# GpSimd's clears and products of the last stage, each behind a given stage of VectorE

## The chip, the cores and the metric

One Trainium2 chip, eight cores, each with its own TensorE (PE), VectorE (DVE), ScalarE (ACT), GpSimd (POOL) and SyncE (SP). The eight cores run the same program on different rows and do not talk to each other. The metric is the device time of one launch in microseconds, that of the slowest core. Lower is better.

## The reference, cut to what matters

Two transformer-like layers in float32. Layer 0 adds causal softmax attention with 8 heads and a small channel mixer to its input. Layer 1, on the last half of each core's rows, adds a gated delta rule (a recurrence over time) and a feed-forward network with binarised weights:

```python
x = L0_attn_tokens                       # (4, 1024, 128)
xn = _layernorm(x)
x = x + attention(xn)[0] + channel_mixer(xn)
xn = _layernorm(x)
x = x + delta_rule(xn) + ffn(xn)

def delta_rule(x):                       # D = 128, H = 4, HD = 32
    q_in, k_in, v_in = split(x @ W_in)
    ctrl = x @ W_ctrl + b_ctrl           # alpha_in (4), beta_in (4), og_in (128)
    q = l2norm(dwconv_silu(q_in, w_q)); k = l2norm(dwconv_silu(k_in, w_k))
    v = dwconv_silu(v_in, w_v)
    alpha = sigmoid(alpha_in) * 0.98 + 0.01
    beta, og, ramp = sigmoid(beta_in), sigmoid(og_in), sigmoid(ramp_logit)
    def step(state, inp):
        old = einsum('bhvk,bhk->bhv', state, kt)
        state = a4 * (state - b4 * outer(old, kt)) + b4 * outer(vt, kt)
        read = rmsnorm(einsum('bhvk,bhk->bhv', state, qt))
        out = ot * (read @ W_out + b_out) * ramp
        return state, out
```

## The kernel before

Each core holds 1024 rows in eight tiles of 128. A long first part computes layer 0's attention tile by tile. Layer 1's recurrence is done in chunks: its 1024 rows are two halves of four tiles, called s = 0 and s = 1. Of half 0 most is done beside the attention. The last stage, `after_attention` on each engine, begins when the eighth tile's attention has been added to X (semaphore `x1_done`), and does the rest of half 0 together with all of half 1. It is written out by hand, one list of calls for each engine, and the order in these lists is the order of execution. Semaphores alone tie the engines together. `S(name)` is a semaphore (several steps can share one, and `count` works out which value a step stands for).

In half 1 the work goes as follows. VectorE works out row moments (`row_moments`, L1645 to L1654), normalises the rows (`f_xn`), TensorE turns them and convolves the keys (`l_conv(1)`, L1184, eight matmuls), VectorE clamps the result (`l_clamp(1)`, which signals `conv1_done`) and the control rows (`f_control`, L1826). ScalarE forms the sigmoids. VectorE sums the squares of the keys and refines their inverse root in three small steps (`refine`: L1876, L1878, L1880), which scale the keys. TensorE multiplies keys by keys, and VectorE's `f_kk` writes the masked product Lc (`Lc_ready`). Then a triangular system is solved on VectorE: `solve_start` gathers Lc into Dc (L2055, L2057) and turns it into Lt (`Lt_ready`), `solve_rows` does 15 rows, each a product "terms" (L2067) and a sum (L2071), and `solve_turn` turns the result into Dt (`Dt_ready`), spreads it into Tc in two masked products (L2085, L2086) and turns that into Zc (`Z_ready`). Between the later rows VectorE adds 16 state sums of half 0 (`b_state`, L1988), each of which waits for a matmul of TensorE (L1374), which in turn waits for the sum before it. TensorE's `b_y(1, ...)` waits for Zc.

GpSimd's own list in this stage: clear the state St (L672), the diagonal decays of half 0 (`decay_diagonal(0, 0)`, tile decI), the gates (`last_gates`: tiles gam_b, laG, laX, gam_b again), the lower left of Lc (`merge_below`, tile Bm), the scaled keys and values (`last_keys`: bD, Rv, Kd, laG, Rv, ogr), the decays of half 1 (decI again), the bias (`gated_bias`: tile sq, twice) and the scaled queries (`last_queries`). All products go through the helper `tt`, so all have the line L551. Each waits for what it reads: Bm for `Lc_ready`, the second gam_b for ScalarE's gam, laX for nothing beyond what laG waited for.

Of the kernel before, what the change touches and what calls it, by code (L numbers as in the profile page):

```python
# [6 lines left out]
ALU = mybir.AluOpType  # L7
# [15 lines left out]
def build(nc, A, out):  # L23
    N, D = A["L0_attn_tokens"].shape
    H, _, E = A["L0_attn_wq"].shape
    NT = N // P
    TILES = NT
# [10 lines left out]
    H1 = 4  # L38
# [13 lines left out]
    with ExitStack() as ctx:  # L52
        def sb(name, shape, dt=F32):
            return ctx.enter_context(nc.sbuf_tensor(name, shape, dt))
# [58 lines left out]
        def count(name, s):  # L113
            _, steps = shared.get(name, (name, [name]))
            assert name not in (first_only if s else last_only)
            earlier = sum(len([x for x in steps if x not in (first_only if half else last_only)]) for half in range(s))
            now = [x for x in steps if x not in (first_only if s else last_only)]
            return earlier + now.index(name) + 1


        def S(name):
            name = shared.get(name, (name,))[0]
            if name not in sems:
                sems[name] = ctx.enter_context(nc.semaphore(name))
            return sems[name]
# [66 lines left out]
        la = la_wide[:, 0:GH].rearrange("p (g h) -> p g h", g=CH)  # L192
        ogr = sb("ogr", [P, CH, D])
        laG = sb("laG", [P, GH, SUB])
        laX = sb("laX", [P, CH, D])
        ones = sb("ones", [P, SUB])
# [280 lines left out]
        def _(g):  # L477
# [67 lines left out]
            def clear(buffer, tiles):  # L545
                g.wait_ge(S("scores_done"), tiles * ROW)
                g.memset(buffer, 0.0).then_inc(S("back_zero"), 1)


            def tt(out, a, b, op, done=None):  # L550
                ins = g.tensor_tensor(out, a, b, op)  # L551
                if done:
                    ins.then_inc(S(done), 1)


            def over(ap, shape, at):
                return ap.unsqueeze(at).to_broadcast(shape)

            G3 = [P, GH, SUB]
            G4 = [P, CH, H1, SUB]  # L560
# [13 lines left out]
            def last_gates(s):  # L574
                g.wait_ge(S("sg_ready"), count("sg_ready", s))
                tt(gam_b[:, :, :].rearrange("p (g h) j -> p g h j", g=CH), over(sg[:, :, H1:2 * H1], G4, 3),
                   below.unsqueeze(1).unsqueeze(1).to_broadcast(G4), ALU.mult, "bm_ready")
                g.wait_ge(S("la_ready"), count("la_ready", s))
                tt(laG[:, :, :], over(la.rearrange("p g h -> p (g h)"), G3, 2), over(below, G3, 1), ALU.mult, "laG_ready")
                tt(laX[:, :, :].rearrange("p g (h e) -> p g h e", h=H1), over(la, G4, 3),  # L580
                   ones[:, :].unsqueeze(1).unsqueeze(1).to_broadcast(G4), ALU.mult, "laX_ready")
                g.wait_ge(S("gam_ready"), count("gam_ready", s))
                g.wait_ge(S("bm_ready"), count("bm_ready", s))
                tt(gam_b[:, :, :], gam_b[:, :, :], gam[:, :, :], ALU.mult, "gam_b_ready")


            def last_keys(s, p):
                bt = sg[:, :, H1:2 * H1]
                g.wait_ge(S("dec_ready"), count("dec_ready", s))
                tt(bD[:, :].rearrange("p (g h) -> p g h", g=CH), bt, dec[:, p, 0:16].rearrange("p (g h) -> p g h", g=CH), ALU.mult, "bD_ready")  # L590
                g.wait_ge(S("kn_ready"), count("kn_ready", s))
                g.wait_ge(S("bD_ready"), count("bD_ready", s))
                kn = qk_n[:, 1, :, :].rearrange("p g (h e) -> p (g h) e", h=H1)
                tt(Rv[:, p, :, SUB:], kn, over(bD[:, :], G3, 2), ALU.mult)
                tt(Kd[:, p, :, :], kn, over(dec[:, p, 16:32], G3, 2), ALU.mult, "Kd_ready")
                tt(gam_m[:, :, :], gam[:, :, :], over(upto_c, G3, 1), ALU.mult, "gam_m_ready")
                g.wait_ge(S("tok2_copied"), count("tok2_copied", s))
                R4 = Rv[:, p, :, :].rearrange("p (g h) j -> p g h j", g=CH)
                tt(R4[:, :, :, 0:SUB], tok[:, 2, :, :].rearrange("p g (h e) -> p g h e", h=H1), over(bt, G4, 3), ALU.mult, "Rv_ready")
                tt(ogr[:, :, :], sg[:, :, 2 * H1:], over(ramp[:, :], [P, CH, D], 1), ALU.mult, "ogr_ready")  # L600


            def last_queries(s, p):
                g.wait_ge(S("qn_ready"), count("qn_ready", s))
                qn = qk_n[:, 0, :, :].rearrange("p g (h e) -> p (g h) e", h=H1)
                tt(Qd[:, :, :], qn, over(dec[:, p, 0:16], G3, 2), ALU.mult, "Qd_ready")
# [38 lines left out]
            def merge_below(s, p):  # L645
                g.wait_ge(S("Lc_ready"), count("Lc_ready", s))
                tt(Bm[:, :, :], Lc[:, p, :, :], over(lower_left, G3, 1), ALU.mult, "Bm_ready")


            def decay_diagonal(s, p):  # L650
                if s:
                    g.wait_ge(S("At_ready"), s)
                tt(decI[:, :, :, :], dec[:, p, 32:48].rearrange("p (g q) -> p q g", g=CH).unsqueeze(3).to_broadcast([P, NB, CH, SUB]),
                   eye.unsqueeze(1).unsqueeze(1).to_broadcast([P, NB, CH, SUB]), ALU.mult, "decI_ready")


            def gated_bias(s, p):
                g.wait_ge(S("ogr_ready"), count("ogr_ready", s))
                tt(sq[:, p, :, :], ogr[:, :, :], over(b_out_sb[:, :], [P, CH, D], 1), ALU.mult, "gated_bias")
                g.wait_ge(S("gated_bias"), count("gated_bias", s))  # L660
                tt(sq[:, p, :, :], sq[:, p, :, :], over(b2row[:, :], [P, CH, D], 1), ALU.add, "bias_ready")
# [7 lines left out]
            merge_below(0, 0)  # L669
            clear(Ax, 8)  # L670
            g.wait_ge(S("x1_done"), TILES)
            g.memset(St[:, :, :], 0.0).then_inc(S("back_zero"), 1)  # L672
            decay_diagonal(0, 0)
            last_gates(1)
            merge_below(1, 1)
            last_keys(1, 1)
            decay_diagonal(1, 1)
            gated_bias(1, 1)
            last_queries(1, 1)

# [345 lines left out]
        def _(pe):  # L1026
# [350 lines left out]
            def b_ms(s, g, blocks=range(NB)):  # L1377
                wait_small(s, "MoT_ready", "acc_ready")
                last = g * NB + blocks[-1] if s else CH * NB
                if last:  # L1380
                    wait(s, f"St{last}_ready")
                if g >= 2:
                    wait(0, "rd_ready")
                wait(1, "Ov_ready")
                for q in blocks:
                    for h in range(H1):
                        r, c = slice(h * E1, (h + 1) * E1), slice(q * SUB, (q + 1) * SUB)
                        ins = pe.matmul(bank(4 + h)[c, g * SUB:(g + 1) * SUB], MoT[r, g, c], St[r, state_before(s, g * NB + q), :],
                                        start=True, stop=True)
                if blocks[-1] == NB - 1 and (s, g + 1) in [(r, last) for r, _, last in READS]:  # L1390
                    ins.then_inc(S("MS_done"), 1)
# [940 lines left out]
```

## Time and profile before

| | us |
|---|---|
| median of 3 runs | 343.03 (342.25 to 343.34) |
| profiled execution | 342.76 |
| its span, slowest core (core 2) | 340.6 |
| spans of all cores | 337.4 to 340.6 |
| last stage, from the last `x1_done` (232.07) to the end | 108.5 |
| GpSimd busy in the whole span | 67.8 |

The profile is of core 2, the slowest. Times in a row are microseconds from the span's start, durations marked ns are nanoseconds. The granted clock of TensorE (PEclk) is a share of its full 2.4 GHz: 1.00 is 2.4 GHz, 0.50 is 1.2 GHz.

### The profile page before, as it was taken

What the parts mean: (1) busy time and instruction counts of PE and PEld (TensorE: products, weight loads), DVE (VectorE), ACT (ScalarE), POOL (GpSimd) and SP (SyncE); (2) the same over time, 40 slices, a digit from 0 to 9 for tenths busy, and PEclk for the clock granted to TensorE, in tenths of its full rate; (3) what the DMA queues carried; (4) which work ended last, traced back from release to release, by engine and by line L of the source; (5) the groups of instructions that cost most, each with busy time, mean ns of one, the idle gap of its engine ahead of it and who ended that gap; (6) DMA issues with size and microseconds to landing.
All of it is one profiled execution on the core that took longest, in us unless ns stands there. A gap on an engine that the chain in (4) does not pass through costs nothing.

```text
span 340.6 us, 6585 instructions; the slowest of 8 cores (337.4 to 340.6 us)
## 1 busy us (share of the span) xinstructions
PE 271.2 (80%) x2599; PEld 189.8 (56%) x2599; DVE 205.7 (60%) x467; ACT 135.5 (40%) x314; POOL 67.8 (20%) x70
## 2 busy tenths in 40 slices
PE   0398879979499999899999999761987968887852
PEld 0245555455355476575776777551574834877831
DVE  2525544664835466577884669968467779452443
ACT  1223431524335364657844455341153362334010
POOL 2200120001972000055513000501051181010000
PEclk9999765959969999999999999977696989997965
DMA  5841000000000000000000000000000000000001
GB/s 120 183 122 64 2 1 0 2 0 0 2 0 0 2 1 3 2 0 2 0 2 3 3 2 3 0 2 0 0 0 4 1 2 0 2 2 2 2 2 31
DMA packets 9549, 4.83 MB, mean 14 GB/s; under 512 B 5168, under 2 KB 9136, under 8 KB 9520
## 3 DMA queue, kind: packets, MB, share of 16 engines
q1 hardware_dynamic: 9520, 4.42, 5.2%
q8 instruction: 21, 0.34, 0.4%
q14 instruction: 8, 0.07, 0.1%
HBM read 4.15 MB, written 0.26 MB: 13 GB/s over the span
## 4 chain that ended last, share of the span: by engine, by line
PE 61%; DVE 22%; ACT 10%; issue 4%; DMA 1%; POOL 0%; SPq 0%; DVEq 0%; ACTq 0%
PE ps_all L1562 10%; PE ps_all L1542 10%; PE ps_all L1525 9%; PE ps_all L1130 5%; PE ps_all L1300 4%; DVE terms L2067 2%; PE ps_all L1596 2%; PE ps_all L1184 2%; PE ps_all L1374 2%; ACT PT L989 2%; DVE nb L2177 2%; PE ps_all L1580 2%; ACT ce L774 2%; DVE gsb L2160 2%; DVE Tt L2071 2%
## 5 line engine op out<-in xcount | busy, mean ns | idle before, releaser
L2177 DVE TENSOR_REDUCE nb<-ps_all 128x1 f32<-128x128 f32 (+7 forms) x64 | 45.3, 750 | 22.6 <-PE ps_all L1549 22.4
L1562 PE MATMUL ps_all<-PT,V 128*64 128x128 f32 x576 | 40.5, 286 | 9.6 <-ACT PT L989 9.4
L1525 PE MATMUL ps_all<-ident,Pbuf 128*128 128x128 f32 x288 | 47.4, 295 | 0.9 <-ACT Pbuf L998 0.9
L2049 DVE COPY PT<-ps_all 128x384 f32<-128x384 f32 (+3 forms) x48 | 25.2, 554 | 37.8 <-PE ps_all L1525 37.4
L998 ACT ACTIVATE Pbuf<-ps_all,nb 128x128 f32<-128x128 f32 (+7 forms) x64 | 46.8, 743 | 1.2 <-DVE nb L2177 1.2
L989 ACT ACTIVATE PT<-ps_all 128x384 f32<-128x384 f32 (+3 forms) x48 | 21.9, 489 | 57.7 <-PE ps_all L1525 57.5
L1562 PEld LDWEIGHTS ps_all<-PT,V 128*64 128x64 f32 x576 | 32.8, 142 | 16.7 <-issue 15.7
L1542 PE MATMUL ps_all<-K,Qp 64*128 64x512 f32 (+3 forms) x192 | 41.6, 539 | 0.1
L1525 PEld LDWEIGHTS ps_all<-ident,Pbuf 128*128 128x128 f32 x288 | 33.6, 149 | 7.6 <-issue 4.6
L1542 PEld LDWEIGHTS ps_all<-K,Qp 64*128 64x128 f32 x192 | 16.7, 195 | 16.5 <-issue 15.4
L1184 PE MATMUL ps_all<-x1T_last,taps 128*128 128x512 f32 x24 | 16.3, 820 | 2.3 <-DVE Lc L1932 0.9
L774 ACT ACTIVATE ce<-ce 128x512 f32<-128x512 f32 x15 | 9.5, 631 | 16.9 <-DVE ce L1855 16.6
L1374 PEld LDWEIGHTS ps_all<-St,Qp 128*128 128x128 f32 x64 | 10.5, 199 | 9.7 <-DVE St L1988 6.1
L1988 DVE TENSOR_TENSOR St<-ps_all,Bc 128x32 f32<-128x32 f32 x32 | 6.0, 188 | 16.1 <-PE ps_all L1374 15.9
L1580 PE MATMUL ps_all<-ident,gsb 128*128 128x128 f32 x32 | 6.8, 349 | 11.1 <-DVE gsb L2160 11.1
L1006 ACT ACTIVATE Rn<-ps_all 128x512 f32<-128x512 f32 x8 | 4.8, 598 | 26.5 <-PE ps_all L1580 26.5
L2067 DVE TENSOR_TENSOR terms<-Tt,Lt 128x2 f32<-128x2 f32 (+14 forms) x30 | 14.7, 492 | 0.6
L1374 PE MATMUL ps_all<-St,Qp 128*128 128x32 f32 x64 | 12.0, 271 | 3.8 <-DVE St L1988 2.9
L510 POOL TENSOR_TENSOR ce<-cy 128x512 f32<-128x512 f32 x2 | 2.1, 1040 | 57.1 <-ACT cy L709 57.1
L998 ACT ACTIVATION_READ_ACCUMULATOR Pbuf<-ps_all,nb 128x1 f32 x64 | 13.4, 210 | 0.0
L2041 DVE COPY K<-ps_all 128x512 f32<-128x512 f32 x8 | 5.5, 691 | 12.3 <-PE ps_all L1130 12.3
L1549 PEld LDWEIGHTS ps_all<-causal,identb 128*128 128x128 bf16 x64 | 3.7, 98 | 15.8 <-issue 15.3
(259 smaller groups left out, 480.1 us busy)
## 6 DMA issues: line engine op xcount, KB each, us to landing
taps<-taps_dram SPq DMA_DIRECT2D x1, 768.0 KB, 4.6
X<-in_L_attn_tokens_dram SPq DMA_DIRECT2D x2, 256.0 KB, 3.9
hT<-in_L_ffn_w_dram SPq DMA_DIRECT2D x2, 256.0 KB, 5.7
kqT<-in_L_attn_wv_dram SPq DMA_DIRECT2D x1, 256.0 KB, 4.7
wq_sb<-in_L_attn_wq_dram SPq DMA_DIRECT2D x1, 256.0 KB, 4.8
wk_sb<-in_L_attn_wk_dram SPq DMA_DIRECT2D x1, 256.0 KB, 6.1
wo_sb<-in_L_attn_wo_dram SPq DMA_DIRECT2D x1, 256.0 KB, 6.6
Tt<-unit_dram SPq DMA_DIRECT2D x1, 256.0 KB, 8.6
```

Source lines behind the costliest of these rows:

```text
L774: ins = act.activation(out, src, func, **kw)
L989: act.activation(turned_weights(p, 1)[:, first * P:last * P], turn_bank(part)[:, 0:(last - first) * P], ACT.Copy).then_inc(S("PTb_copied"), 1)
L998: act.activation(weights_of(p, hh)[:, 0:W], heads_banks(p, hh)[:, 0:W], ACT.Exp, bias=nb[:, u:u + 1], accum_out=rs[:, u:u + 1]).then_inc(S ...
L1130: pe.matmul(bank(at + c), weights[:, 2 * pair:2 * pair + 2, :].rearrange("p h e -> p (h e)"), TT[:, half * HALF:(half + 1) * HALF], start= ...
L1184: ins = pe.matmul(bank(qkv_bank(1, i)), taps[:, i, k, :], x1T_last[:, k:k + CH * P], start=(k == 0), stop=(k == 3))
L1374: pe.matmul(state_bank(s), Ax[:, n % NB, n // NB, :], St[:, state_before(s, n), :], start=True, stop=True).then_inc(S(f"AS{n}_done"), 1)
L1525: ins = pe.transpose(turn_bank(part)[:, (j - first) * P:(j - first + 1) * P], weights_of(p, hh)[:, j * P:(j + 1) * P], ident[:, :])
L1542: pe.matmul(heads_banks(p, hh)[:, c * 512:c * 512 + w], Qp[r, tile, pair, :], K[r, pair, c * 512:c * 512 + w], start=True, stop=False)
L1562: ins = pe.matmul(bank(5)[64 * hh:64 * hh + 64, pair * P:(pair + 1) * P], V[:, j, (2 * pair + hh) * E:(2 * pair + hh + 1) * E], turned_wei ...
L2049: v.tensor_copy(turned_weights(p, 0)[:, first * P:last * P], turn_bank(part)[:, 0:(last - first) * P]).then_inc(S("PTa_copied"), 1)
L2067: v.tensor_tensor(part, Tt[:, 0:i, :, 0:i].rearrange("p c b j -> p b c j"), Lt[:, 0:i, :, i].rearrange("p j b -> p b j").unsqueeze(2).to_b ...
L2177: v.tensor_reduce(nb[:, u:u + 1], heads_banks(p, hh)[:, 0:W], AX.X, ALU.max, negate=True).then_inc(S("max_ready"), 1)
```

## The change

GpSimd's list of the last stage gets three waits on stages of VectorE, and two products are put elsewhere:
- The clear of St, and with it the first decI, waits for `conv1_done` too.
- laX is formed after the second gam_b, not before it.
- Bm waits for `Lt_ready` as well as `Lc_ready`.
- decI of half 1, ogr and the two sq products wait for `Dt_ready`, with decI now ahead of ogr.

```diff
@@ last_gates
                 tt(laG[:, :, :], over(la.rearrange("p g h -> p (g h)"), G3, 2), over(below, G3, 1), ALU.mult, "laG_ready")
-                tt(laX[:, :, :].rearrange("p g (h e) -> p g h e", h=H1), over(la, G4, 3),
-                   ones[:, :].unsqueeze(1).unsqueeze(1).to_broadcast(G4), ALU.mult, "laX_ready")
                 g.wait_ge(S("gam_ready"), count("gam_ready", s))
                 g.wait_ge(S("bm_ready"), count("bm_ready", s))
                 tt(gam_b[:, :, :], gam_b[:, :, :], gam[:, :, :], ALU.mult, "gam_b_ready")
+                tt(laX[:, :, :].rearrange("p g (h e) -> p g h e", h=H1), over(la, G4, 3),
+                   ones[:, :].unsqueeze(1).unsqueeze(1).to_broadcast(G4), ALU.mult, "laX_ready")
@@ last_keys
                 tt(R4[:, :, :, 0:SUB], tok[:, 2, :, :].rearrange("p g (h e) -> p g h e", h=H1), over(bt, G4, 3), ALU.mult, "Rv_ready")
+
+            def last_out_gates(s):
                 tt(ogr[:, :, :], sg[:, :, 2 * H1:], over(ramp[:, :], [P, CH, D], 1), ALU.mult, "ogr_ready")
@@ the list of calls
             g.wait_ge(S("x1_done"), TILES)
+            g.wait_ge(S("conv1_done"), count("conv1_done", 1))
             g.memset(St[:, :, :], 0.0).then_inc(S("back_zero"), 1)
             decay_diagonal(0, 0)
             last_gates(1)
+            g.wait_ge(S("Lt_ready"), count("Lt_ready", 1))
             merge_below(1, 1)
             last_keys(1, 1)
+            g.wait_ge(S("Dt_ready"), count("Dt_ready", 1))
             decay_diagonal(1, 1)
+            last_out_gates(1)
             gated_bias(1, 1)
             last_queries(1, 1)
```

GpSimd at the start of the last stage, before (the names in brackets are the semaphores waited for; `conv` stands for `conv1_done`, `solve` for `Lt_ready` and `Dt_ready`, `sigmoid` for the gates of ScalarE):

```order
L672 MEMSET St 128x544 [waits x1_done]
L551 TENSOR_TENSOR decI<-dec,masks 128x512
L551 TENSOR_TENSOR gam_b<-sg,masks 128x512 [waits sigmoid]
L551 TENSOR_TENSOR laG<-la_wide,masks 128x512 [waits la_ready]
L551 TENSOR_TENSOR laX<-la_wide,ones 128x512
L551 TENSOR_TENSOR gam_b<-gam_b,gam 128x512 [waits betas_ready,gam_ready]
L551 TENSOR_TENSOR Bm<-Lc,masks 128x512 [waits Lc_ready]
```

The same place in the changed kernel:

```order
L676 MEMSET St 128x544 [waits conv,x1_done]
L551 TENSOR_TENSOR decI<-dec,masks 128x512
L551 TENSOR_TENSOR gam_b<-sg,masks 128x512 [waits sigmoid]
L551 TENSOR_TENSOR laG<-la_wide,masks 128x512 [waits la_ready]
L551 TENSOR_TENSOR gam_b<-gam_b,gam 128x512 [waits betas_ready,gam_ready]
L551 TENSOR_TENSOR laX<-la_wide,ones 128x512
L551 TENSOR_TENSOR Bm<-Lc,masks 128x512 [waits Lc_ready,solve]
```

St and Bm have one more wait each, and laX has changed places with the second gam_b. Further on in GpSimd's list, from the last product of `last_keys`, before:

```order
L551 TENSOR_TENSOR Rv<-tok,sg 128x16x32 [waits tok_copied]
L551 TENSOR_TENSOR ogr<-sg,ramp 128x512
L551 TENSOR_TENSOR decI<-dec,masks 128x512 [waits At_ready]
L551 TENSOR_TENSOR sq<-ogr,b_out 128x512 [waits betas_ready]
L551 TENSOR_TENSOR sq<-sq,b2row 128x512 [waits gated_bias]
```

and in the changed kernel:

```order
L551 TENSOR_TENSOR Rv<-tok,sg 128x16x32 [waits tok_copied]
L551 TENSOR_TENSOR decI<-dec,masks 128x512 [waits At_ready,solve]
L551 TENSOR_TENSOR ogr<-sg,ramp 128x512
L551 TENSOR_TENSOR sq<-ogr,b_out 128x512 [waits betas_ready]
L551 TENSOR_TENSOR sq<-sq,b2row 128x512 [waits gated_bias]
```

decI has moved ahead of ogr, and its new wait holds all four. The lists of the other engines are the same in both kernels.

## Rows read from the trace of the kernel before

**Rows 1.** The page: busy time by engine; the chain that ended last, by engine.

```profile
PE 271.2 (80%) x2599; PEld 189.8 (56%) x2599; DVE 205.7 (60%) x467; ACT 135.5 (40%) x314; POOL 67.8 (20%) x70
...
PE 61%; DVE 22%; ACT 10%; issue 4%; DMA 1%; POOL 0%; SPq 0%; DVEq 0%; ACTq 0%
```

**Rows 2.** Chain of waits of the last stage: start, us on the chain, what.

```profile
233.03 0.99 DVE mean L1649
...
253.71 1.14 DVE rt L1876
```

**Rows 3.** Timeline, VectorE: start, duration, line, operation, out<-in, forms, count, idle before.

```profile
232.72 0.17 DVE L1645 TENSOR_TENSOR mean<-stats 128x4 f32<-128x4 f32 x1
...
232.99 1.03 DVE L1649 TENSOR_SCALAR mean<-mean 128x4 f32<-128x4 f32 x1
...
253.71 1.12 DVE L1876 TENSOR_TENSOR rt<-rn 128x16 f32<-128x16 f32 x1
254.87 0.17 DVE L1878 SCALAR_TENSOR_TENSOR rt<-rt,ss 128x16 f32<-128x16 f32 x1
...
259.72 1.54 DVE L2055 TENSOR_SCALAR Dc<-Lc,masks 128x256 f32<-128x256 f32 x1
...
280.24 1.23 DVE L2067 TENSOR_TENSOR terms<-Tt,Lt 128x392 f32<-128x392 f32 x1
...
284.94 0.45 DVE L2085 TENSOR_SCALAR Tc<-Dt,masks 128x256 f32<-128x256 f32 x1
```

**Rows 4.** Timeline, GpSimd, of the same stage.

```profile
232.93 1.07 POOL L551 TENSOR_TENSOR decI<-dec,masks 128x512 f32<-128x512 f32 x1
...
251.59 1.05 POOL L551 TENSOR_TENSOR laX<-la_wide,ones 128x512 f32<-128x512 f32 x1
253.53 1.27 POOL L551 TENSOR_TENSOR gam_b<-gam_b,gam 128x512 f32<-128x512 f32 x1 [0.89 <-ACT gam L774]
259.77 1.26 POOL L551 TENSOR_TENSOR Bm<-Lc,masks 128x512 f32<-128x512 f32 x1 [4.97 <-DVE Lc L1932]
...
279.51 1.26 POOL L551 TENSOR_TENSOR sq<-ogr,b_out 128x512 f32<-128x512 f32 x1
280.85 1.75 POOL L551 TENSOR_TENSOR sq<-sq,b2row 128x512 f32<-128x512 f32 x1
```

**Rows 5.** Single lines (ns min/median/max, first and last start); one row of half 0's timeline.

```profile
L2055 DVE TENSOR_SCALAR Dc<-Lc,masks x2: 423/982/1541, 204.5 to 259.7; 128x256 f32<-128x256 f32 x2
...
L1837 DVE SCALAR_TENSOR_TENSOR cy<-qkv_in,conv_w,cy x3: 739/743/1236, 150.7 to 154.6; 128x512 f32<-128x512 f32 x3
...
228.98 0.84 DVE L2067 TENSOR_TENSOR terms<-Tt,Lt 128x392 f32<-128x392 f32 x1
```

**Rows 6.** Stretches: length, PE, PEld, DVE, ACT, POOL busy, PEclk, DMA; last row core 4.

```profile
240.19:243.60 3.41, 3.41 (x5) 1.35 (x4) 0.29 (x1) 0.00 (x0) 0.00 (x0) 0.50 0.00 0
...
277.73:281.14 3.41, 3.41 (x6) 1.86 (x7) 1.20 (x3) 1.17 (x2) 3.33 (x4) 0.50 0.00 0
...
284.56:287.97 3.41, 2.49 (x12) 1.18 (x10) 3.28 (x9) 0.00 (x0) 0.00 (x0) 1.00 0.00 0
...
274.65:278.06 3.41, 2.81 (x5) 1.26 (x5) 3.10 (x6) 1.95 (x3) 2.25 (x2) 0.50 0.00 0
```

**Rows 7.** Timeline, TensorE; the second row is core 4's.

```profile
238.56 6.17 PE L1184 MATMUL ps_all<-x1T_last,taps 128*128 128x512 f32 x8 [0.69 <-ACT x1T_last L774]
...
234.24 5.17 PE L1184 MATMUL ps_all<-x1T_last,taps 128*128 128x512 f32 x8 [0.69 <-ACT x1T_last L774]
...
277.69 2.08 PE L1210 MATMUL ps_all<-x1T_last,w1T 128*128 128x512 f32 x2 [2.02 <-ACT hT L774]
...
283.37 0.30 PE L1374 MATMUL ps_all<-St,Qp 128*128 128x32 f32 x2
...
286.62 0.41 PE L1374 MATMUL ps_all<-St,Qp 128*128 128x32 f32 x2 [0.92 <-DVE St L1988]
286.86 1.10 PE L1184 MATMUL ps_all<-x1T_last,taps 128*128 128x512 f32 x2
```

## Prediction, made before the changed kernel was run

> **What bounds the kernel now.** I read the page first. GpSimd is busy for 20% of the span [rows 1], and the chain of waits gives it 0%: TensorE holds 61% and VectorE 22% of that chain. So nobody waits for a GpSimd result, and moving GpSimd's work can matter only through what it does to others while it runs. The chain of waits through the last stage, read in order of time, shows where: it runs through VectorE instructions that are far too long for their size. "mean", a product over 4 numbers per partition, stands there with 0.99 us, "rt", over 16 numbers, with 1.14 [rows 2].
>
> The two timelines, laid side by side, say why. Each stretched VectorE instruction [rows 3] lies over a GpSimd product [rows 4] and ends just after it:
> - L1649 starts 0.06 after decI and takes 1.03 us; the row above it, of the same size, takes 0.17. Excess 0.86.
> - rt (L1876) starts 0.18 after gam_b and takes 1.12, where the next, as small, takes 0.17. Excess 0.95.
> - Dc (L2055) starts 0.05 *before* Bm, and takes 1.54. The same line of the first half, with no GpSimd work beside it, takes 0.42 [rows 5]. Excess 1.12.
> - the row products "terms" at 280.24 take 1.23; the same size in the first half takes 0.84 [rows 5]. Excess 0.39, the rest of the first sq product.
>
> So a whole GpSimd product holds such a VectorE instruction back, until about 0.14 us before the product's end (decI ends at 234.00, "mean" has 0.17 left from 233.85). The other direction is there too: the second sq product takes 1.75, the first, of equal size, 1.26 [rows 4], since "terms" runs ahead of it.
>
> The Trainium skill has this as a rule ("SBUF — State Buffer", section "Who interferes with whom"): VectorE instructions with two SBUF inputs, or in a two-port mode, share a port pair with GpSimd, and whichever starts first holds it for its whole instruction while the other blocks. The trace agrees on the blocking. On "first" it does not: Dc started 0.05 us before Bm and lost, and its shortest and longest durations, 423 and 1541 ns, are these two cases [rows 5]. What the sum would be by that rule is the first rival.
>
> **The change part by part.** Durations are from the profiled execution, 342.76 us, of which 340.6 is the span and 2.16 lies around it; the median of the runs is 343.03, 0.27 above. I make the sum against 342.76. Times are kept in the clock of the trace of before.
>
> *1. St and the first decI behind conv1_done.* Removed from under "mean": 0.86 us, all on the chain, since DVE, ScalarE and DVE again follow each other there up to the eight tap matmuls of L1184. Those start 0.86 earlier. But they run at a granted clock of 0.50 (1.2 GHz), which is still 0.50 in 240.19 to 243.60 [rows 6]. If the clock rises when it did, 0.86 us at half the speed is worth 0.43. Bounds: 0.86, if the rise moves along; 1.43, if it comes earlier as on core 4, where the same eight matmuls took 5.17 us against 6.17 on the core shown [rows 7]. I take 0.43, as the seven other cores are near the row shown. What the wait brings: decI (1.07) now runs after the clamp of the convolution, over the clamp of the control rows (L1826). That may hold it for up to 0.9, but ScalarE needs it only after three sigmoid steps, so I charge 0.1. **Sum so far: -0.33.**
>
> *2. laX behind gam_b.* gam_b itself starts when ScalarE has gam, so it keeps its place. Now laX (1.05 [rows 4]) follows it without a gap. VectorE has three small instructions in that place: L1876, L1878, L1880, each with two SBUF inputs. Before, one of them waits once, for gam_b, and the last ends at about 255.25 (254.87 + 0.17 + 0.04 + 0.17). Now laX starts at 254.75, 0.12 ahead of L1878, and lets go at 254.75 + 0.05 + 1.05 - 0.14 = 255.71; one or two small ones still follow: 255.85 to 256.1. That costs 0.6 to 0.85. It rests on L1878 being held too. Its own kind of instruction was: L1837, the same operation over 512 numbers, took 1236 ns beside a GpSimd product and 743 without [rows 5]. The other end is a gain of 0.95, should rt slip ahead of gam_b (0.28 us of copy that laX held up before is gone) and the next two not wait. I take 0.7, as the keys, their transposes and Lc all follow with no slack. **Sum: +0.37 at Lc.**
>
> *3. Bm behind Lt_ready.* Dc loses its 1.12. But Lt_ready also releases VectorE's next two-input instruction, the first "terms". That is the meeting of Dc and Bm over again: one signal, VectorE 0.03 to 0.05 ahead, Bm for 1.26. Between a gain of 1.12 (terms unhurt) and 0 (terms held as Dc was) the nearest row is Dc, so 0; two short instructions slipping through would give 0.4. Bm ends earlier with respect to the rows that need it. **Sum: +0.37.**
>
> *4. decI, ogr and the two sq products behind Dt_ready.* Taken from under the terms of 280.24 and the next ones: 0.39 and some more, but the state product of 283.37 [rows 7] ends at 283.67 whatever VectorE does, so Dt can come only some 0.3 earlier. The +0.37 is halved on the way by the slow stretch 277.73 to 281.14 [rows 6]: +0.2. Dt_ready: -0.1.
> Then the new price. Dt_ready releases Tc (L2085) and decI together. Tc is the same operation as Dc, of the same size, by a column of the same mask. So Tc waits as Dc did: 1.07 - 0.14 = 0.93. Behind Tc stands a second Tc (L2086), behind decI stands ogr, as large as the first sq (1.26), now waiting while Tc runs. At a boundary the one who waits has come in so far (rt between gam_b and the next product), so ogr goes next and the second Tc waits 1.26 - 0.14 = 1.12. Bounds 0 and 2.05; I take 2.05, as both meetings have their row in Dc. Behind Tc wait the transpose Z, the state sum and through them TensorE. **Sum at the state product of 286.62: +1.95.**
>
> *5. TensorE's clock.* Before the state product of 286.62 TensorE idles 0.92 us for VectorE [rows 7], and the clock stays at 1.00 (2.4 GHz). The gap now is 0.92 + 1.95 = 2.9. The nearest row is the gap of 2.02 before 277.69, after which the clock is 0.50 in 277.73 to 281.14, against 1.00 in 284.56 to 287.97 [rows 6]. A pair of 512-column matmuls takes 2.08 us there and 1.10 at full clock [rows 7], so of some 3 us of solid TensorE work in such a stretch 47% is lost: 1.4. Ends: 0 (it does not fall) and 3 (it stays low for twice as long). **Sum: +3.35**, carried to the end, since the rest of the chain is TensorE's. 342.76 + 3.35 = **346.1**.
>
> Queued behind the held products on GpSimd is only Qd, whose own input, the query rows, comes long after them; b_bias, which reads sq, stands behind seven more state sums on VectorE. On both I charge nothing.
>
> **The rivals.**
> *VectorE goes first where both are released together* (the page's rule, since VectorE starts 0.05 earlier in the rows). For: it is first in time. Against: Dc. Then Bm lets the first terms pass (-0.4, which the slow stretch halves), the first Tc passes, and decI comes in between the two Tc: 0.93. Working: -0.1 - 0.2 + 0.93 = +0.6 at the state product, and no fall of the clock: 343.4. Two waits stand ahead of decI now; if they delay it by 0.1, this case comes about too.
> *Faster: the small ones are not held.* It decides at rt: if rt starts before gam_b (0.10 earlier in my count, against 0.18 later now) and the next two pass, 0.95 goes; with 0.43 from "mean" and 0.4 from Bm that is 1.8, and 0.3 more at terms, if both Tc pass. Half of 0.4 is lost again: 342.76 - 1.9 = 340.9. Against it stand Dc and L1837.
> *One turn only:* decI comes in before Tc, ogr does not. +0.8 at the state product, gap 1.7, clock falls: 342.76 + 0.8 + 1.4 = 345.0.
> *The clock stays low for longer*, as on core 4, where it was 0.50 in 274.65 to 278.06 too, the second such stretch in a row [rows 6]: 346.1 + half of 3.4 = 347.8.
>
> **How the numbers follow.** Forecast 346.1: 0.43. One turn 345.0: 0.15. Longer low clock 347.8: 0.10. VectorE first, 343.4: 0.20. Faster, 340.9: 0.12. A run of this kernel can be told from no change by about 0.3%, 1.03 us. So slower is 0.43 + 0.15 + 0.10 = 0.68, the same 0.20, faster 0.12. The range leaves out the faster case and what lies beyond the longest: from 342.9, the first rival less 0.5 for its unknown first part, to 348.0.
>
> **What would show it.** "mean" at 0.17 instead of 1.03 shows step 1. L1878 or L1880 at about 1 us shows step 2; all three at 0.17 the faster case. The first terms at over 1 us shows step 3. L2085 at about 1.4 and L2086 at about 1.5 show step 4; L2085 at 0.45 would overturn it. A TensorE gap of near 3 us before the state products and a clock of 0.50 behind it show step 5. The forecast is wrong if GpSimd, released by the same signal, comes after VectorE.

## The result, and the profile after

| | before | after |
|---|---|---|
| six runs of each, median (us) | 343.14 (342.25 to 343.48) | 350.94 (345.01 to 371.08) |
| ratio, 95% interval | | 1.0135 (1.0101 to 1.0169) |
| profiled execution (us) | 342.76 | 349.76 |
| its span on the slowest core | 340.6 (core 2) | 347.7 (core 7) |
| spans of all cores | 337.4 to 340.6 | 341.6 to 347.7 |

Medians, here and below, are of all runs, whereas ratios leave out every run more than 1.5% above the fastest of its kernel (here 352.11 and 352.22, in which a single core took 350, and 371.08, in which cores 0 to 3 ran at a clock of 0.77 to 0.78), so the ratio lies below that of the medians. Put on the profiled execution of before it gives 342.76 x 1.0135 = 347.4 us. The forecast was 346.1, slower, in a range of 342.9 to 348.0; the profiled execution itself, whose rows are read below, took 349.76.

The line numbers of VectorE and TensorE are 7 higher than before. Its page has, as [rows 1] before, the busy time and the chain by engine, and also TensorE's clock in 40 slices:

```profile
PE 276.5 (80%) x2599; PEld 193.9 (56%) x2599; DVE 208.6 (60%) x467; ACT 135.9 (39%) x314; POOL 67.3 (19%) x70
...
PEclk9999956969879999999999999885978985898855
...
PE 65%; DVE 20%; ACT 9%; issue 4%; DMA 1%; POOL 0%; SPq 0%; DVEq 0%; ACTq 0%
```

TensorE is busy for 5.3 us longer with the same 2599 matmuls: part of the loss is speed, not waiting. VectorE's timeline on core 7, against [rows 3]:

```profile
232.18 0.17 DVE L1656 TENSOR_SCALAR mean<-mean 128x4 f32<-128x4 f32 x1
...
245.21 1.16 DVE L1833 TENSOR_SCALAR ctl<-ctl 128x544 f32<-128x544 f32 x1
...
252.50 0.18 DVE L1883 TENSOR_TENSOR rt<-rn 128x16 f32<-128x16 f32 x1
252.71 1.18 DVE L1885 SCALAR_TENSOR_TENSOR rt<-rt,ss 128x16 f32<-128x16 f32 x1
253.93 0.97 DVE L1887 SCALAR_TENSOR_TENSOR rn<-rt,rn 128x16 f32<-128x16 f32 x1
...
259.36 0.43 DVE L2062 TENSOR_SCALAR Dc<-Lc,masks 128x256 f32<-128x256 f32 x1
...
261.27 0.16 DVE L2074 TENSOR_TENSOR terms<-Tt,Lt 128x2 f32<-128x2 f32 x1
...
261.66 0.95 DVE L2074 TENSOR_TENSOR terms<-Tt,Lt 128x8 f32<-128x8 f32 x1
...
283.96 1.35 DVE L2092 TENSOR_SCALAR Tc<-Dt,masks 128x256 f32<-128x256 f32 x1
285.23 1.44 DVE L2093 TENSOR_SCALAR Tc<-Dt,masks 128x256 f32<-128x256 f32 x1
...
287.42 2.08 DVE L2103 COPY Tx<-Tc 32x512 f32<-32x512 f32 x2
```

GpSimd's timeline, against [rows 4]:

```profile
252.59 1.27 POOL L551 TENSOR_TENSOR gam_b<-gam_b,gam 128x512 f32<-128x512 f32 x1 [1.89 <-ACT gam L781]
253.82 1.04 POOL L551 TENSOR_TENSOR laX<-la_wide,ones 128x512 f32<-128x512 f32 x1
261.31 1.26 POOL L551 TENSOR_TENSOR Bm<-Lc,masks 128x512 f32<-128x512 f32 x1 [6.45 <-DVE Lt L2067]
...
284.00 1.07 POOL L551 TENSOR_TENSOR decI<-dec,masks 128x512 f32<-128x512 f32 x1 [7.66 <-DVE Dt L2089]
285.03 1.41 POOL L551 TENSOR_TENSOR ogr<-sg,ramp 128x512 f32<-128x512 f32 x1
286.52 1.29 POOL L551 TENSOR_TENSOR sq<-ogr,b_out 128x512 f32<-128x512 f32 x1
287.88 1.33 POOL L551 TENSOR_TENSOR sq<-sq,b2row 128x512 f32<-128x512 f32 x1
```

Read side by side, the old holds are gone ("mean" 1.03 to 0.17, Dc 1.54 to 0.43), and new ones stand elsewhere: decI now holds the clamp of the control rows (L1833, 0.44 before); one wait at rt became two, at the next two instructions; the second row product waits for Bm; the two Tc wait for decI and ogr; and the first two copies into Tx, 0.82 together where nothing runs beside them (experiment 2 below), wait for the two sq products. Dt_ready released VectorE 0.04 us ahead of GpSimd, and VectorE waited all the same.

TensorE behind the two Tc, against [rows 7]; after the "..." core 4 instead of core 7:

```profile
287.55 0.64 PE L1381 MATMUL ps_all<-St,Qp 128*128 128x32 f32 x2 [2.52 <-DVE St L1995]
288.00 2.05 PE L1191 MATMUL ps_all<-x1T_last,taps 128*128 128x512 f32 x2
...
290.20 3.60 PE L1307 MATMUL ps_all<-Zc,Bx 128*128 128x128 f32 x16
...
294.04 3.60 PE L1307 MATMUL ps_all<-Zc,Bx 128*128 128x128 f32 x16
...
288.23 3.60 PE L1307 MATMUL ps_all<-Zc,Bx 128*128 128x128 f32 x16
...
292.07 1.97 PE L1307 MATMUL ps_all<-Zc,Bx 128*128 128x128 f32 x16
```

The idle time has grown from 0.92 to 2.52 us. Behind it everything TensorE does takes nearly twice as long, up to the second output product `b_y` (L1307) on core 7, up to the first on core 4. The stretches say why: length, busy time of each engine, then the granted clock, ahead of DMA share and GB/s (three of core 7, the last of core 4):

```profile
287.50:290.10 2.60, 2.55 (x6) 1.28 (x6) 2.54 (x4) 0.00 (x0) 1.64 (x2) 0.50 0.00 0
290.10:294.00 3.90, 3.90 (x20) 3.90 (x20) 1.26 (x4) 2.05 (x4) 0.00 (x0) 0.50 0.00 0
294.00:297.80 3.80, 3.80 (x20) 3.80 (x19) 0.81 (x2) 0.34 (x2) 0.00 (x0) 0.52 0.00 0
...
292.00:294.10 2.10, 2.10 (x20) 2.10 (x19) 0.81 (x2) 0.27 (x2) 0.00 (x0) 0.97 0.00 0
```

The stage as a table, from the timelines: start of each step in microseconds after the last `x1_done` of that core.

| step | before, core 2 | after, core 7 | after, core 4 |
|---|---|---|---|
| clamp of the keys | 12.70 | 12.42 | 12.26 |
| keys scaled (qk_n) | 23.21 | 23.68 | 23.52 |
| maps of half 0 (`b_maps`, L1973 before) | 40.20 | 40.33 | 40.18 |
| first Tc | 52.87 | 52.71 | 52.54 |
| state product behind the idle time | 54.55 | 56.30 | 56.13 |
| first output product | 55.87 | 58.95 | 58.78 |
| maps of half 1 | 78.51 | 85.01 | 82.78 |
| last sum into res | 105.86 | 113.77 | 109.51 |

Cores 0 to 3 and 7 look like core 7 (+7.9 us), cores 4 to 6 like core 4 (+3.7). On core 7 the change is worth -0.2 up to Dt, at the two Tc it loses 1.9, and the larger part of what follows is clock.

### The profile page after: what moved, and what is told of

It reads as the page before. It is cut to its first block, busy times and chain, and to the rows that moved or that the text cites. A ratio compares the mean times of both kernels' runs of the same rounds, so it can differ in the third digit from the quotient of the medians.

```text
span 347.7 us, 6588 instructions; the slowest of 8 cores (341.6 to 347.7 us)
## 1 busy us (share of the span) xinstructions
PE 276.5 (80%) x2599; PEld 193.9 (56%) x2599; DVE 208.6 (60%) x467; ACT 135.9 (39%) x314; POOL 67.3 (19%) x70
## 4 chain that ended last, share of the span: by engine, by line
PE 65%; DVE 20%; ACT 9%; issue 4%; DMA 1%; POOL 0%; SPq 0%; DVEq 0%; ACTq 0%
PE ps_all L1569 9%; PE ps_all L1549 9%; PE ps_all L1532 8%; PE ps_all L1307 6%; PE ps_all L1137 5%; PE ps_all L1191 4%; PE ps_all L1381 2%; PE ps_all L1603 2%; ACT PT L996 2%; DVE nb L2184 2%; DVE gsb L2167 2%; PE ps_all L1556 2%; PE ps_all L1587 2%; PE ps_all L1089 1%; DMA X<-in_L_attn_tokens_dram 1%
## 5 line engine op out<-in xcount | busy, mean ns | idle before, releaser
L1191 PE MATMUL ps_all<-x1T_last,taps 128*128 128x512 f32 x24 | 17.7, 884 | 2.3 <-DVE Lc L1939 0.9
L1381 PEld LDWEIGHTS ps_all<-St,Qp 128*128 128x128 f32 x64 | 12.1, 229 | 12.3 <-DVE St L1995 8.2
L1381 PE MATMUL ps_all<-St,Qp 128*128 128x32 f32 x64 | 13.5, 297 | 5.6 <-DVE St L1995 4.5
L1587 PE MATMUL ps_all<-ident,gsb 128*128 128x128 f32 x32 | 5.8, 308 | 11.1 <-DVE gsb L2167 11.1
```

Source lines behind the costliest of these rows:

```text
L1191: ins = pe.matmul(bank(qkv_bank(1, i)), taps[:, i, k, :], x1T_last[:, k:k + CH * P], start=(k == 0), stop=(k == 3))
L1381: pe.matmul(state_bank(s), Ax[:, n % NB, n // NB, :], St[:, state_before(s, n), :], start=True, stop=True).then_inc(S(f"AS{n}_done"), 1)
```

## The experiments

Theory: GpSimd's products hold VectorE at the two Tc, TensorE idles, and its clock falls. Rivals: the later laX is what costs; the late place of the products as such; the clock falls for other reasons. Ratios are against the kernel before on the same chip; 0.001 is 0.34 us.

**1. The last part alone.**

```diff
+            g.wait_ge(S("Dt_ready"), count("Dt_ready", 1))
             decay_diagonal(1, 1)
+            last_out_gates(1)
```

> The kernel before with one part of the change alone: decI(1), ogr and sq of half 1 wait for the Tx product's transposes (Dt_ready), the other three parts are left out. Theory (VectorE's two products that make Tx, Tc1 and Tc2, run against decI and ogr, take 1.35 and 1.44 us as in the changed kernel instead of some .45, and the late state then costs a stretch of low TensorE clock): Tc1 and Tc2 of 1.3 to 1.5 us, about 2 us more ahead of the state product, and a time of 346 to 349 us, so nearly all of what the change costs or a little more. Rival one (the later laX, with rt2 and rn behind it on VectorE, is what costs): no more than 344.5 us, within .4% of before. Rival two (all of the slower TensorE comes from where the parts fall together): 344 to 345.5 us, with Tc1 and Tc2 long but the clock back at full by the second output product.

Measured: 347.53 us, ratio 1.0156 (1.0121 to 1.0191): as much as the whole change, so laX is not the cause. One core of this kernel, core 3, shows the hold without the fall of the clock:

```profile
284.05 0.41 PE L1379 MATMUL ps_all<-St,Qp 128*128 128x32 f32 x2 [1.42 <-DVE St L1993]
...
286.25 0.41 PE L1379 MATMUL ps_all<-St,Qp 128*128 128x32 f32 x2 [0.85 <-DVE St L1993]
286.50 1.95 PE L1305 MATMUL ps_all<-Zc,Bx 128*128 128x128 f32 x16
```

Its second Tc ends as late as elsewhere, but the tap matmuls ahead ran at the low clock and ended later, so TensorE idled for 1.42 us, not 2.52, and the output products took 1.95. Core 4 of the kernel before has the same timing ahead of Tc; against it the maps of half 1 come 2.7 us later (80.89 against 78.20), against 4.3 and 6.5 on the other cores. Of it 0.85 us are a second idle time, behind the stretched copies into Tx.

**2. The change without the last part** (the three other edits stay).

> The changed kernel without its last part: the state's clearing and decI(0) behind conv1_done, laX behind gam_b, Bm behind Lt_ready, but decI(1), ogr and sq where they were before. Theory: the mean is .17 us, rt2 and rn wait as in the changed kernel (+.4 us on q and k), Dc is .43 instead of 1.54 and the terms keep one wait of some .9; Tc1 and Tc2 stay near .45; 342.5 to 343.5 us, within .3% of before. Rival one (laX costs): 344.5 us or more with rt2 and rn as late as in the changed kernel. Rival two (the falls of the clock come from the earlier start of the convolution too): 344 to 345.5 us with the long x product of the second half at .5 for longer than before.

Measured: 341.77 us, ratio 0.9985 (0.9971 to 0.9999). Both Tc are back at 0.44 and 0.43, the copies at 0.82, rt2 and rn still at 1.18 and 0.97. The stage ends at 105.36 to 105.54 on all cores, 0.4 earlier than before on most. So three of the four edits together are a small gain, and the fourth is the whole loss.

**3. TensorE kept busy in the idle time.**

```diff
                 for k in range(4):
                     l_conv(0, (k,))
+                    if k == 2:
+                        wait(1, "tok2_copied")
+                        for _ in range(3):
+                            pe.matmul(bank(5), taps[:, 0, 0, :], x1T_last[:, 0:CH * P], start=True, stop=True)
```

> The changed kernel with three more matmuls of 128 x 512 on TensorE, into a PSUM bank that nothing reads, where TensorE stood idle for 2.52 us ahead of the state product; nothing of the result is touched. The three take 3 times .55 us at the full clock, so the idle time falls to some .9 us, as in the kernel before. Theory (about 2 us of the cost are VectorE's wait, the rest is TensorE's clock after the idle stretch): the state product comes as late as in the changed kernel, but the two products for the output are 1.95 us each instead of 3.60 and the time is 344.5 to 346 us, 2 to 4 us below the changed kernel's. Rival (the clock stays low for another reason, or the added matmuls only delay what follows): no better than the changed kernel, 347.5 us or more.

TensorE of core 2 (the first row holds the added matmuls, each counted twice):

```profile
283.84 2.73 PE L1467 MATMUL ps_all<-x1T_last,taps 128*128 128x512 f32 x6
...
288.99 1.95 PE L1307 MATMUL ps_all<-Zc,Bx 128*128 128x128 f32 x16
291.00 1.95 PE L1307 MATMUL ps_all<-Zc,Bx 128*128 128x128 f32 x16
```

Measured: 346.05 us, ratio 1.0108 (1.0079 to 1.0137). VectorE waits as in the changed kernel (Tc 1.36 and 1.45), yet all eight cores have both output products at 1.95: the clock fell because TensorE idled, and matmuls whose result nobody reads keep it up (granted clock 1.00 in 283.00 to 286.00 and in 288.99 to 292.95). They took 2.73 us, not the 1.65 expected, and fill the whole idle time: since the profile counts each of these matmuls twice, a row of 1.10 us with x2 is one matmul and not a pair, and the eight of `l_conv(1)` are four in the kernel. The maps of half 1 come at 81.1 on seven cores, 3.9 us ahead of the changed kernel's cores 0 to 3 and 7 and 1.7 ahead of its cores 4 to 6. But from the maps to the last sum it takes 28.8 us on all cores, where before has 27.35 on most: the gain is partly lost again, and the time is just above the 344.5 to 346 of the theory.

**4. Writes without reads.**

```diff
-            decay_diagonal(1, 1)
-            last_out_gates(1)
+            g.wait_ge(S("At_ready"), 1)
+            g.memset(decI[:, :, :, :], 0.0).then_inc(S("decI_ready"), 1)
+            g.memset(ogr[:, :, :], 0.0).then_inc(S("ogr_ready"), 1)
```

> The changed kernel where decI(1) and ogr are no longer products but are cleared by two memsets at the same place behind the same wait, so that GpSimd writes there and reads nothing; the diagonal decays and the output gates of half 1 are left out by that. Theory (it is two-operand reads of GpSimd and VectorE at one time that hold VectorE): Tc1 and Tc2 of .4 to .5 us, the state product about 2 us earlier than in the changed kernel, the clock as before, 342.5 to 344 us. Rival (the place is bad in itself: whatever stands there writes into SBUF beside VectorE, or its result is late for At and the output): Tc1 or Tc2 above 1 us, or short but the output as late as in the changed kernel, 346 us or more.

VectorE and GpSimd of core 1:

```profile
282.90 0.69 DVE L2093 TENSOR_SCALAR Tc<-Dt,masks 128x256 f32<-128x256 f32 x1
283.52 0.69 DVE L2094 TENSOR_SCALAR Tc<-Dt,masks 128x256 f32<-128x256 f32 x1
...
284.95 2.14 DVE L2104 COPY Tx<-Tc 32x512 f32<-32x512 f32 x2
...
282.93 0.52 POOL L684 MEMSET decI<- 128x512 f32 x1 [7.71 <-DVE Dt L2090]
283.39 0.67 POOL L685 MEMSET ogr<- 128x512 f32 x1
284.14 1.27 POOL L551 TENSOR_TENSOR sq<-ogr,b_out 128x512 f32<-128x512 f32 x1
285.48 1.32 POOL L551 TENSOR_TENSOR sq<-sq,b2row 128x512 f32<-128x512 f32 x1
```

Measured: 343.29 us, ratio 1.0007 (0.9989 to 1.0025). The ratio is that of six runs at 342.0 to 343.3. The other five took 348.3 to 349.6, with one to three cores at spans of 345.5 to 347.6; no trace of such a run was kept, so that memsets in this place cost nothing is shown for the six alone. In those the time is as the theory had it, the mechanism is not: a memset stretches each Tc too, by 0.25 us on seven cores. On core 0 the first Tc took 1.16 us with both memsets beside it, the second 1.50, but beside the first sq product, which does read. The first two copies into Tx, beside the sq products, take 2.14 us on the seven cores, about as in the changed kernel. So it is not reads alone. The Trainium skill ("SBUF — State Buffer", section "Who interferes with whom") has a VectorE instruction with two SBUF inputs contend only with GpSimd instructions that read SBUF. If Tc's column of a mask counts as the second input, these rows speak against that; the same section lets tensor_scalar, and copies, contend for the whole pair in a two-port mode, which would fit Tc, the copies into Tx and the clamp of the control rows, but no run here shows their mode. Without a hold Tc does 256 numbers per partition in 0.44 us, that clamp 544 in the same time, so they may not share one. On the seven cores TensorE idles for at most 1.11 us, and the output products stay at 1.95.

**5 to 7. Each other part alone.** Edit 5 is the wait on conv1_done, 6 the order of laX and gam_b, 7 the wait on Lt_ready, each in the kernel before.

> The kernel before with the wait on conv1_done ahead of the state's clearing and decI(0) alone. Theory: the mean of the last tile is .17 us instead of 1.03, the tap matmuls start .86 us earlier, but at the low clock end only some .3 us earlier, so the first clamp ce1 comes .3 to .35 us earlier and the time falls by .2 to .4 us (ratio .9988 to .9994). Rival one (the whole .86 us comes through): ratio .9975. Rival two (decI beside the clamp and the control products takes it back): ratio 1.000 or more, with ce1 earlier but q and k as late as before.

> The kernel before with laX behind gam_b in half 1 alone. Theory: rt goes from 1.12 to .17 us, but rt2 and rn, held by gam_b and laX, from .17 each to 1.18 and .97, so q and k come some .85 us later, and Lc with them; the time rises by .4 to .9 us (ratio 1.001 to 1.0026). Rival one (the order of the two products doesn't matter, two products hold VectorE for the same sum): q and k within .1 us of before, ratio 1.000. Rival two (TensorE's transposes wait longer and the clock falls): over 2 us, ratio above 1.006.

> The kernel before with Bm of half 1 behind Lt_ready alone. Theory: Dc is .43 us instead of 1.54 and the second of the small terms .95 instead of .17, so the solve's first rows come .3 us earlier and the time falls by 0 to .4 us (ratio .9988 to 1.000). Rival one (the hold only moves): first or second terms longer by 1.1 us, ratio 1.000. Rival two (the later Bx, which waits for Bm on ScalarE, delays the exponentials of the third clamp): ratio 1.001 or more.

Measured: ratios 1.0019 (1.0008 to 1.0030), 1.0058 (1.0046 to 1.0070) and 1.0005 (0.9996 to 1.0013). The instructions named in the theories behave as expected; the times of edits 5 and 6 do not.
- Edit 5: the clamp comes at 12.27, 0.43 earlier, the maps of half 1 0.15 earlier (78.35), and then the time to the last sum is 28.6 us instead of 27.35. The expected -0.3 became +0.65. The second rival named such a ratio, but for another reason: q and k come 0.25 earlier here, not as late as before.
- Edit 6: q and k are 0.6 later (23.8), and on six cores the low clock now still covers the first two tap pairs of the last convolution. Core 2:

```profile
280.60 2.04 PE L1184 MATMUL ps_all<-x1T_last,taps 128*128 128x512 f32 x2 [0.60 <-ACT hT L774]
...
282.72 2.05 PE L1184 MATMUL ps_all<-x1T_last,taps 128*128 128x512 f32 x2
```

  [rows 7] has 1.10 for such a pair at the full clock. 0.6 us of delay became 2 us of time: the second rival, short of its full size.
- Edit 7: maps of half 1 as before, and cores of one execution part into two kinds: on three the last sum comes at 105.85, on four at 107.1 to 107.3. Here is the same kernel at the same step of its end (the two stretches of 4 us from 89 us after the last `x1_done`), first a core of the one kind (4), then one of the other (1):

```profile
320.04:324.04 4.00, 2.92 (x80) 2.36 (x79) 1.79 (x7) 0.60 (x1) 0.00 (x0) 1.00 0.00 0
324.04:328.04 4.00, 1.63 (x38) 1.15 (x37) 2.50 (x10) 0.42 (x2) 0.00 (x0) 0.55 0.02 4
...
318.76:322.76 4.00, 2.85 (x44) 2.52 (x44) 1.75 (x7) 0.60 (x1) 0.00 (x0) 0.66 0.00 0
322.76:326.76 4.00, 2.66 (x102) 2.12 (x81) 1.81 (x8) 0.42 (x2) 0.00 (x0) 0.50 0.00 0
```

  The clock goes down near the end in any case; on core 1 it does so some 3 us earlier (an estimate from 0.66 and 0.55), and the time from the maps to the last sum is 28.6 us, not 27.4. On core 2 of edit 5 it falls as early (0.65 in 318.21 to 322.21), so this goes with the loss of edit 5 too. The fall is not all of it: on core 2 of experiments 2 and 8 it comes at the same place behind the maps, and the times are 27.24 and 28.76. Around the maps themselves the clock is 1.00 in experiment 2 and 0.50 in experiment 8 (in the 0.5 us on either side), and the long product just behind them (w2T) takes 3.84 us against 4.68.

**8. The four products later still.**

```diff
-            g.wait_ge(S("Dt_ready"), count("Dt_ready", 1))
+            g.wait_ge(S("conv0_done"), count("conv0_done", 1))
```

> The changed kernel with the last wait put further back: decI(1), ogr and sq wait for the last clamp's convolution (conv0_done) instead of Dt_ready. Theory (it is the meeting with Tc1, Tc2 and the copies into Tx that costs, not the late place as such): Tc1 and Tc2 of .45, the copies at .82 and .85 as in the kernel before, both output products 1.95 us, and a time within .3% of before (341.5 to 343.5). Rival (these products are late for what needs them, or they meet the last clamp's products on VectorE): 344 us or more, with a wait on GpSimd in the row ahead of At or of the output's last step, or with operations after the last clamp stretched by some 1 us each.

Measured: 343.19 us, ratio 1.0016 (1.0007 to 1.0026). Tc 0.45 and 0.44, output products 1.95, nothing waits for the late results. So it is the meeting, not the lateness. The maps of half 1 come 0.4 earlier than before on five cores (78.05 to 78.2); the end takes 28.75 us, as in experiment 5.

**9. A gentler order.** In the kernel before:

```diff
+            g.wait_ge(S("conv1_done"), count("conv1_done", 1))
             g.memset(St[:, :, :], 0.0).then_inc(S("back_zero"), 1)
@@ last_gates: the second gam_b first, then laX
+                g.wait_ge(S("rn_ready"), count("rn_ready", s))
                 g.wait_ge(S("gam_ready"), count("gam_ready", s))
...
+                g.wait_ge(S("Txb_ready"), count("Txb_ready", 0))
@@ the list of calls
+            g.wait_ge(S("D_ready"), count("D_ready", 1))
             merge_below(1, 1)
```

> The kernel before with GpSimd's products of the middle of the last stage put where VectorE has nothing to lose: the state's clearing and decI(0) behind conv1_done, gam_b behind rn_ready, laX behind the second copy of Tx in half 0, Bm behind D_ready; the last part of the change is left out. Theory (a product of GpSimd costs what it holds on VectorE): mean, rt, rt2 and rn .17 each, Dc .43, q and k 1.1 to 1.3 us earlier against the last transpose than in the kernel before, At earlier by .5 to 1.3 us, and 341 to 342.2 us, a little below before. Rival (the clock decides: work that comes earlier only meets a low clock for longer, or the last 27 us of a core take 1.4 us more): q and k as early as said, but 342.4 us or more.

VectorE, then TensorE's first two tap pairs of the last convolution, on core 7:

```profile
251.60 0.17 DVE L1880 TENSOR_TENSOR rt<-rn 128x16 f32<-128x16 f32 x1
251.81 0.17 DVE L1882 SCALAR_TENSOR_TENSOR rt<-rt,ss 128x16 f32<-128x16 f32 x1
...
258.31 0.59 DVE L2071 TENSOR_TENSOR terms<-Tt,Lt 128x2 f32<-128x2 f32 x1
...
278.96 2.05 PE L1188 MATMUL ps_all<-x1T_last,taps 128*128 128x512 f32 x2 [0.60 <-ACT hT L778]
...
281.09 2.05 PE L1188 MATMUL ps_all<-x1T_last,taps 128*128 128x512 f32 x2
```

Measured: 341.71 us, ratio 0.9981 (0.9966 to 0.9995), faster than both kernels, though not separable from experiment 2. The holds are all but gone: q and k come 1.3 to 1.5 us earlier than before, the maps of half 0 2.4 earlier on six cores. Then the low clock meets the taps (-1.0 to -1.3 at Tc, -1.2 to -1.6 at the maps of half 1), and the end takes 28.8 us: 105.7 to 106.1 at the last sum, 0.2 earlier to 0.2 later than on most cores before. Two cores before end at 107.0 and 107.2, and none does here; beyond that the profile does not show where the 0.65 us come from. The rival described the mechanism, the theory the time.

**10. Only the sq products later**, behind conv0_done; decI and ogr as in the changed kernel.

> The changed kernel with only the two sq products put further back, behind conv0_done; decI(1) and ogr stay behind Dt_ready. Theory (decI and ogr hold Tc1 and Tc2, and the sq products hold the first copies into Tx by another 1.2 us): Tc1 and Tc2 of 1.35 and 1.44 us as in the changed kernel, the first two copies .85 instead of 2.08, the clamp of the last convolution 1.2 us earlier; the idle time of TensorE ahead of the state product is still 2.5 us and the clock falls as in the changed kernel, so 345.5 to 348 us. Rival (the sq products are what sends the clock down): both output products at 1.95 us and 344.5 us or less.

Measured: 349.21 us, ratio 1.0211 (1.0183 to 1.0239), slower than expected. The copies are back at 0.82, and next to nothing is gained: the last clamp comes only 0.3 us earlier, the maps of half 1 at 84.8 to 84.9 instead of 85.0 where both output products are slow, the idle time is still 2.52 on six cores, and five have both output products at 3.60. At the low clock TensorE's own taps (2.05) cover the stretched copies; only where the clock stays up do they cost their 0.85 (experiment 1, core 3).

**11. A delay without GpSimd.** In the kernel before, for half 1:

```diff
+                for k in range(4 if s else 0):
+                    v.tensor_scalar(Tc[:, :, 0:SOLVED], blocks, upper_rows, None, ALU.mult).then_inc(S(f"again{k}"), 1)
+                    wait(s, f"again{k}")
                 v.tensor_scalar(Tc[:, :, 0:SOLVED], blocks, upper_rows, None, ALU.mult)
```

> The kernel before with Tc1 of half 1 written four more times with the same values, each behind the one before, at .46 us apiece: a delay of 1.8 us on VectorE at the place where the changed kernel waits, with no product of GpSimd moved. Theory (GpSimd's holding costs what any delay there costs, 1.8 us and the low clock that follows TensorE's idle time): TensorE idle for 2.6 to 2.8 us ahead of the state product, output products at 3.60 us, 346 to 349 us. Rival one (a delay alone costs its length): 343.9 to 344.6 us with output products of 1.95. Rival two (the delay is hidden by TensorE's other work): 343 us or less.

VectorE, then TensorE, of core 7:

```profile
281.78 1.87 DVE L2088 TENSOR_SCALAR Tc<-Dt,masks 128x256 f32<-128x256 f32 x4
...
285.35 0.63 PE L1376 MATMUL ps_all<-St,Qp 128*128 128x32 f32 x2 [2.82 <-DVE St L1990]
...
287.93 3.60 PE L1302 MATMUL ps_all<-Zc,Bx 128*128 128x128 f32 x16
...
291.68 1.95 PE L1302 MATMUL ps_all<-Zc,Bx 128*128 128x128 f32 x16
```

Measured: 345.98 us, ratio 1.0106 (1.0086 to 1.0126), +3.6 us for a delay of 1.9, on all eight cores alike (maps of half 1 at 82.9, last sum at 109.7). Only the first output product is at 3.60 (granted clock 0.50 up to 291.50, 1.00 from 291.68), hence the lower end of what was expected. That is what the changed kernel's cores 4 to 6 lose. No product of GpSimd is moved here, so the hold costs what a delay at this place costs: its length, and at least about as much again in clock.

## Why the prediction came out as it did

The direction, the place of the loss and the larger part of the mechanism were as forecast, and 347.4 lies in the range, 1.3 above the forecast. That it does is in part luck: step 5 cost more than its upper end on the cores that were slowest in the profile, and that execution, 349.76, lies above the range. Point by point:
- **Step 1, mean and the start of the convolution.** Taken as -0.43 +0.1; the clamp came 0.28 to 0.44 earlier. The tap matmuls took 6.6 to 6.7 us instead of 6.17, so about half of the 0.86 was lost to the low clock, as argued. decI held the clamp of the control rows for 0.7, and by the sum of the keys' squares (18.25 on core 7, 18.37 before) 0.16 of the gain was gone, against the 0.1 charged.
- **Step 2, laX.** Taken as +0.7; core 7 went from -0.12 at that sum to +0.47 at q and k, so +0.6. The way there was another: rt started 0.09 ahead of gam_b and passed (0.18), where the step had it held again, and gam_b and laX held the next two (L1878 and L1880, here L1885 and L1887, 1.18 and 0.97). Two waits were forecast and two came, so the size is right with one of the three instructions wrong.
- **Step 3, Bm and the first terms: this step failed.** Taken as 0, because "terms" was to be held as Dc was. The first terms passed (0.16) and the second waited for 0.95, which left 0.3 of Dc's gain: the maps of half 0 were +0.1, not +0.37. The alternative of 0.4 that the step named came close. The same signal, with VectorE 0.04 us ahead, gave a hold at Tc and none at the first terms: the lead does not decide it. The sizes differ, 256 numbers per partition against 2, and so do the operations, but no run here varied either alone.
- **Step 4, the two Tc.** Taken as 0.93 and 1.12; they took 0.91 and 1.01 more (1.35 and 1.44). The state product came 1.75 later, against +1.95: 0.06 of the difference lies ahead of Tc, the rest at the two Tc. The copies into Tx, held by sq for 1.25, were not in the sum at all; they cost next to nothing on most cores because the clock had fallen (experiments 1 and 10).
- **Step 5, the clock: the mis-sized term.** That a gap of this size brings the clock down was right (2.52 us, forecast 2.9; experiments 3 and 11). Taken as 1.4 with ends of 0 and 3, since one row of a pair of taps was its measure. It is the output products that are hit: 1.65 us for each, and one on three cores, both on five, plus 0.95 for the taps. From the state product to the maps of half 1 the cores lost 2.7 (82.78 - 56.13 against 78.51 - 54.55) or 4.75. The end then gave back 0.6 on cores 4 to 6 and took 1.4 on the others, which no step had. So the term of 1.4 measured 2.1 to 6.2 with the end, and 4.75 alone is beyond its upper end of 3. The slowest core sets the time, so the rival of the longer low clock (347.8) describes five of eight cores in this execution, if at too low a price.
- **The rivals.** "VectorE first" fell at Tc, which was held although it started 0.04 ahead. "Faster" fell with the second and third of the small instructions, though its first condition, rt ahead of gam_b, came true. "One turn only" fell with the second Tc. What the prediction did not have: the parts do not add. Alone, the first three are worth +0.65, +2.0 and +0.2 us, together -0.5 (experiment 2). The rows of experiments 5 to 7 suggest why, as each edit shifts where the clock's low stretches fall.

## What to carry to other kernels

A wait that moves a large GpSimd product behind a stage of VectorE can just move the collision to what VectorE runs next, as all three waits did here; look at what VectorE runs until GpSimd's products are done (5.2 us for the four behind Dt_ready), copies included, before choosing the signal. Where VectorE's delay leaves TensorE idle just ahead of long matmuls, the delay can cost a multiple of its length (1.9 us cost 3.6 in experiment 11 and up to 7.9 in the changed kernel); test it with a plain delay or a few matmuls that nobody needs, which tell waiting from clock. Gains of a few tenths ahead of such a stretch are no gains until the end of the core is read too.

## What had not been expected of the hardware

- A GpSimd memset, which reads nothing, stretched a VectorE tensor_scalar from 0.44 to 0.69 us on seven cores; on the eighth it took 1.16 beside two memsets (experiment 4).
- GpSimd's products hold VectorE's copies as well: 2.08 us for two that take 0.82.
- 2.73 us of matmuls whose result nobody reads kept the granted clock at its upper level for both output products, which saved 3.3 us on cores where both had been slow.
- The time from the maps of half 1 to the last sum comes in several lengths: 26.7 us on cores with one slow output product, 27.35 on most cores before, 28.6 to 28.8 in experiments 3, 5, 8 and 9. A shift of 0.15 us at the maps went with a change from the second to the third on most cores (experiment 5). When the clock falls near the end is one part of it, its level around the maps another (edit 7); what sets either stays open.
